# Five indirectly fetched cells of a pair's fourteen, and no gather wait on GpSimd, in a graph network's first layer

**Profile.** The page is one execution under the profiler, slowest core; times in us unless marked ns, Lnnn a source line. Parts: engine busy times, 40 slices in busy tenths (PEclk is TensorE's granted clock), DMA queues, the critical chain, the costliest instruction groups (busy, mean ns, idle before and its releaser), DMA issues. The chain is left out here.

```text
span 13182.9 us, 299219 instructions
## 1 busy us (share of the span) xinstructions
PE 9197.3 (70%) x91134; PEld 7613.6 (58%) x91184; DVE 7183.4 (54%) x25868; ACT 2951.2 (22%) x8235; POOL 5344.5 (41%) x5426
## 2 busy tenths in 40 slices
PE   5867777777777777677777773788882565555655
PEld 5867777776767777535555553566661454444543
DVE  8974444444444444556666666455555455555556
ACT  3531111112111111231122122111111222232323
POOL 3633333332333333215555550444441555555552
PEclk8878888888888888788889886888886555555555
DMA  1013333333333333352222223333332111111113
GB/s 48 26 39 87 86 87 86 87 88 104 85 89 88 86 87 87 100 200 65 66 68 67 66 69 94 99 104 102 101 99 63 39 40 39 39 39 39 40 39 60
DMA packets 951063, 988.53 MB, mean 75 GB/s; under 512 B 135877, under 2 KB 856109, under 8 KB 950445
## 3 DMA queue, kind: packets, MB, share of 16 engines
q1 hardware_dynamic: 787270, 639.02, 17.2%
q0 software_dynamic: 163072, 340.82, 11.8%
q10 hardware_dynamic: 487, 6.55, 0.2%
HBM read 847.57 MB, written 144.69 MB: 75 GB/s over the span
## 5 line engine op out<-in xcount | busy, mean ns | idle before, releaser
L1229 PE MATMUL psum<-ring 128*128 128x128 bf16 x23640 | 2028.1, 255 | 1005.7 <-issue 925.6
L1229 PEld LDWEIGHTS psum<-ring 128*128 128x128 bf16 x23640 | 1831.3, 118 | 1206.4 <-issue 1159.5
L494 POOL DMA_INDIRECT ring<-att_table,idx x1592 | 1552.3, 975 | 1293.0 <-ACT idx L481 698.7
L1166 DVE TENSOR_SCALAR ring<-sel,iota_col 128x640 bf16<-128x640 bf16 x1576 | 536.5, 383 | 2232.6 <-PE psum L1229 2198.4
L1173 DVE TENSOR_SCALAR state<-iota_row,state 128x128 f32<-128x128 f32 x5488 | 1495.5, 362 | 0.0
L1685 POOL DMA_INDIRECT state<-rel_table,state x1120 | 1067.2, 953 | 1020.9 <-ACT state L1783 677.2
L1152 POOL DMA_INDIRECT ring<-rows,idx x784 | 742.1, 947 | 1474.1 <-PE psum L1229 1248.0
L1152 POOL DMA_INDIRECT ring<-gcn_table,idx x784 | 742.2, 947 | 1469.7 <-PE psum L1229 1244.5
L1398 POOL DMA_INDIRECT state<-hyp_table,state x784 | 754.5, 962 | 859.7 <-ACT state L1475 652.8
L1244 PE MATMUL psum<-state 64*128 64x128 f32 x15680 | 1060.0, 277 | 15.5 <-issue 15.5
L1244 PEld LDWEIGHTS psum<-state 64*128 64x128 f32 x15680 | 946.4, 188 | 64.3 <-issue 25.0
(11 more groups left out here) (445 smaller groups left out, 16713.1 us busy)
## 6 DMA issues: line engine op xcount, KB each, us to landing
ring<-xparts SPq DMA_DIRECT2D x1332, 192.0 KB
sel<-drow SPq DMA_DIRECT2D x788, 160.0 KB
ring<-srow SPq DMA_DIRECT2D x544, 128.0 KB
rel_table<-tout SPq DMA_DIRECT2D x98, 512.0 KB, 2.6
xparts<-state SPq DMA_DIRECT2D x42, 672.0 KB, 3.6
ring<-att_table,idx POOLq DMA_INDIRECT x1592
ring<-rows SPq DMA_DIRECT2D x56, 448.0 KB
rows<-acc SPq DMA_DIRECT2D x42, 448.0 KB
```

The lines of the kernel that those rows point to most:

```text
L494: pool.indirect_dma_start(out=ring[:, u, k, 0:width], out_offset=None, in_=table, in_offset=bass.IndirectOffsetOnAxis(ap=idx[:, u, k:k + 1 ...
L1166: ins = nc.vector.tensor_scalar(reach[u % 2][:, t, :], wanted[u], at[:, :], None, ALU.is_equal)
L1229: last = nc.tensor.matmul(rowsP[v][:, j * P:(j + 1) * P], reach[v][:, t, j * P:(j + 1) * P], xwin[u][:, t, i, :], start=(t + i == 0), stop ...
```

**Old kernel.**

| what | before |
|---|---|
| median of 3 executions | 13178.07 us (13157.80 to 13190.94) |
| the profiled execution's own time | 13185.12 us |
| its span in the profile | 13182.9 us |
| TensorE (PE) busy | 9197.3 us, 70% |
| VectorE (DVE) busy | 7183.4 us, 54% |
| GpSimd (POOL) busy | 5344.5 us, 41% |
| ScalarE (ACT) busy | 2951.2 us, 22% |
| mean granted TensorE clock | 0.791 |
| first fetch of the first pass, last of the second | 934.0 us, 5477.4 us |

**Task.**

```python
def spmm(edge_row, edge_col, edge_val, m):
    gathered = edge_val[:, None] * m[edge_col]
    return jax.ops.segment_sum(gathered, edge_row, num_segments=N_NODES)
h = spmm(edge_row, edge_col, edge_val, x @ W1)
h = jax.nn.relu(h)
out = spmm(edge_row, edge_col, edge_val, h @ W2)
...
x = _layernorm(x + _L0_gnn_ref(x, src, dst, edge_weight, L0_gnn_W1, L0_gnn_W2), axis=-1)
```

**Patch.** The second number of `JQ`, the cells that an odd group fetches by indirect DMA, goes from 2 to 3. From it follow `JP` = (5, 4), the matmuls and selections of an odd group's gather, the ScalarE copy to `got` (128 x 512 in place of 128 x 640 for odd groups), the width of the list of wanted edges that is loaded, the index lists, and the number of fetches. GpSimd's wait for the gathers is removed; it waits for the copied indices alone. The scatter keeps its 7 cells a group.

```diff
-JQ = (2, 2)
+JQ = (2, 3)
 JP = (SJ - JQ[0], SJ - JQ[1])
 QA = (0, JQ[0])
 QP = JQ[0] + JQ[1]
...
                             for u in range(4):
-                                if u % 2 == 0:
-                                    pool.wait_ge(sem("gat"), sg * GB + it * 4 + (u + 6))
-                                    pool.sem_inc(sem("issued"), 1)
                                 pool.wait_ge(sem("staged"), sg * GB + it * 4 + (u + 1))
                                 pool.sem_inc(sem("issued"), 1)
                                 for q in range(JQ[u % 2]):
```

**After the run.** About level: a run takes 0.49% more time than it did.

The changed kernel took 13256.21 us (median; 13218.71 to 13278.35) beside 13193.28 us for the kernel before (13157.80 to 13224.00) on the same chip: a ratio of 1.0049, 95% interval [1.0035, 1.0063]. It is about half a per cent slower.

What follows compares the result with a forecast made beforehand. TensorE was taken to set the pace in `cell_pass`, at 11.25 us a pair. Six matmuls fewer at 0.50 us over 392 pairs saved 195 us, less a little for the clock: 13000 us, range 12830 to 13170.

Steps and rivals of the forecast that it cites:

- The single matmuls are the fp32 scatter draining, 6.77 us: In `cell_pass`, single matmuls before the next dense gather were read as the scatter draining, leaving 4.48 of 11.25 us for the gather.
- Six matmuls fewer give 0.50 us a pair, 195 us: Odd group's gather on TensorE: 6 of 60 matmuls a pair go, saving 138 to 248 us over 392 pairs, likeliest 195.
- The fifth fetch takes 6.3 of 11 us and doesn't bound: GpSimd: a fifth indirect DMA of 947 ns a pair; five with about 0.3 us between issues don't bound.
- The fetches start earlier and nothing waits for them: GpSimd without its wait: fetches start once the index copy is made, are needed one pair later; the scatter should not wait.
- The clock: TensorE's grant may fall to half more often with less dense gather, or the beat between pairs shift; no size summed.
- The prediction's way to slower: Every gather at half clock takes 5.4 us, a pair 12.2 us: 368 us more, 13546 us; slower by over 0.3% had chance 0.10.

**Why the prediction was wrong.**

**Main cause.** The forecast gave the fifth indirect fetch of a pair no price, and it cost about 504 us (3.9%), more than everything that the change saved. That is what the changed kernel took more than one that differs from it only in that GpSimd makes four fetches a pair in place of five. The removed wait saved 419 us by itself (3.2%), and the six matmuls 57 us on top of that (0.4%). By these differences the kernel comes out 0.2% slower, which is the ratio of 1.0022 measured on the second chip and no independent check, since the fetch's price is taken from it; the first chip gave 1.0049.

A fetch costs that much because from some 2.5 to 3.4 us after a pair's first fetch until 1 us after its last TensorE's matmuls come only singly or a few at a time (the crawl), and because these fetches stand in a ring with TensorE: the next round of fetches waits for ScalarE's copy of their indices, the copy for a group's scatter, and the scatter for a gather that is slow until the fetches have been made. With all fetches left out of the two passes a pair took 6.78 us in the trace and the kernel 11375 us instead of 12918 us, 3.93 us less a pair. With five plain transfers of the same size a pair, made by SyncE in place of GpSimd's fetches, the crawl was gone too and the kernel took 11878 us instead of the changed kernel's 12921 us.

**"The single matmuls are the fp32 scatter draining, 6.77 us."** This reading failed first, and the price of the fetches was lost with it. Without fetches the same 56 scatter matmuls took 3.32 us with the next gather dense behind them. The sparse stretch of 3.25 us in the kernel before was TensorE held up, and it lies where the fetches lie: it starts 2.5 us after the start of the first fetch (8.20 after 5.71 us, counted from 2000) and ends 1 us after the end of the last (11.45 after 10.41). The row that could have told it was there: 206 us of idle time in 1000 us put down to "issue" before the gather's matmuls.

**"Six matmuls fewer give 0.50 us a pair, 195 us."** Measured on top of the removed wait: 57 us, 0.14 us a pair. The forecast took TensorE as the bound. Without the wait the gather lies under the fetches, and in the traces with four fetches, it ends 1.5 us after the last of them with 60 matmuls and 1.0 us after it with 54.

**"The fifth fetch takes 6.3 of 11 us and doesn't bound."** This is the step that made the forecast wrong. (Its own terms, five times 0.947 and 0.3 us, give 6.2 us, which changes nothing.) GpSimd's busy share is no measure here, since the fifth fetch lengthens the ring. It cost 504 us or 1.29 us a pair without the wait; with the wait kept, the fifth cell alone cost 563 us or 1.44 us a pair, although six matmuls fewer came with it. That the first of these is near the 1.25 us from one fetch to the next fits a ring lengthened by one fetch, but a traced round also shows the scatter at half clock behind the longer crawl, and the two shares were not separated.

**"The fetches start earlier and nothing waits for them."** True that the scatter hardly waits for their data, but the worth of starting earlier was put at zero. The wait alone removed saved 419 us: the old ring ran fetches, crawl end, whole gather (5.94 us at clock 0.52 in the traced pair), next fetches; the new one, in which the fetches wait for the index copy alone, has a part of the scatter in the gather's place. That the forecast missed by no more than 1.9% of the time is luck: two effects of 400 to 500 us that it put at nothing nearly cancel.

**The clock.** It was named as what can't be summed, and it did move: the granted clock over 1500 to 2500 us was 0.86 before, 0.83 after, 0.92 with the wait alone removed and 0.78 with the fifth cell alone (the last two on another chip). The prediction's way to slower, every gather at the half clock, is not what came: a gather's matmul had a mean of 257 ns before and 228 ns after, and it was the scatter's that rose, from 277 to 354 ns. Half clock lies behind crawls: in the changed kernel 0.83 in a crawl and 0.50 in the scatter behind it, and 0.99 to 1.00 from 930 to 2250 us without fetches. But it doesn't lie behind every crawl: with the wait alone removed one of 3.16 us, 1.57 us of it busy, was followed by 0.50; with the fifth fetch left out of the changed kernel one of 3.11 us, 1.47 us of it busy, by 1.00. The Trainium skill, "TensorE: Matmul & The Clock Gate", section "What's actually happening", says that the throttled state is the default and activity releases it. The traces agree in so far as the half clock, where it was read, came behind a stretch in which TensorE had little to do (1.19 of 4.53 us in the changed kernel).

**Not settled.** Why a fetch by GpSimd holds TensorE back. It is not the fetched bytes as such, since SyncE's five transfers of the same size caused no crawl; but those also read fixed rows, so indirect addressing, scattered rows and descriptors made in software were not told apart. TensorE still ran some 40 to 56 matmuls after the first fetch, which looks like a stock of instructions used up; that is an inference. The Trainium skill, "Runtime: NRT & Kernel Launch", section "Instruction fetch mechanics", says that a sequencer fetches its instructions by a DMA queue of its own, and that a taken branch to outside of what it holds makes it wait for such a fetch. The trace doesn't bear it out for this loop: between 960 and 3100 us of the changed kernel the profile's instruction queues carried one packet in all, while the crawls went on, and with the transfers made by SyncE TensorE ran the same loop without a crawl.

**What to carry to other kernels.**

Idle time put down to "issue", with matmuls coming singly, is a stall to be explained before any matmul is priced; see whether it begins and ends with another engine's work, and leave that work out once to learn its price. An engine busy for half the time can still set the pace, when its work and its releaser stand in one ring: write down who releases whom around the loop, and price a change by what it adds to that ring or takes out of it. Here it paid to take the gather out of the ring (419 us), and a cell moved from matmuls to a fetch would have had to save more than the 1.3 us a pair that the fetch cost.

**What the runs showed of the hardware.**

Indirect fetches by GpSimd slow TensorE: with four to a pair its matmuls come at 1 to 6 per 0.7 to 1.4 us from some 2.5 to 3.4 us after the first fetch's start until about 1 us after the last one's end, though it waits for none of their data. All 1568 fetches of 128 rows of 512 B cost 1542 us, 12% of the kernel or 0.98 us each; the fifth of a pair cost 1.3 us. The same number of bytes moved by SyncE's plain DMAs cost no such stretch.

Completions come late in a crawl. In the changed kernel the gather's first 30 matmuls were recorded by about 2009 us, and the compare and the copy that wait for them started at 2013.91 and 2013.98 us: a matmul's recorded place there runs ahead of its effect by some 5 us.
